# Causal attention: the diagonal mask of the row maxima added by VectorE and not by TensorE

### What is the reference?

```python
scores = jnp.einsum('bhqd,bhkd->bhqk', q, k) / jnp.sqrt(jnp.float32(HEAD_DIM))
causal = jnp.tril(jnp.ones((S, S), dtype=bool))
scores = jnp.where(causal, scores, -jnp.inf)
attn = jax.nn.softmax(scores, axis=-1)   # subtracts each row's maximum
ctx = jnp.einsum('bhqk,bhkd->bhqd', attn, v)
```

### What does the change do?

TensorE's mask matmuls and the selection matrix go, and the four score tiles are plain matmuls. On VectorE a diagonal bank's one reduction over 512 columns becomes four `tensor_tensor_reduce` of 128 columns: each adds the mask, now float32 in SBUF, to a tile, writes the masked tile to SBUF and puts its maximum where it is wanted. A one-column memset takes the wait for both banks of a pair ahead of the first. Both attentions use it.

```diff
--- before.py
+++ after.py
@@ -592,6 +592,8 @@
         cut = [sb(f"cut{i}", [P, ROWG, PARTS, SLOTS * 4], BF16) for i in range(2)]
         zero = sb("zero", [P, ROWG, SLOTS * 4], F32)
         rest = sb("rest", [P, ROWG, SLOTS * 4], F32)
+        masked = sb("masked", [P, ROWG, CH], F32)
+        pause = sb("pause", [P, 1], F32)
         mrow = [sb(f"mrow{i}", [MPARTS, P], BF16) for i in range(2)]
         oT = [sb(f"oT{i}", [P, CH], F32) for i in range(2)]
         st = [ps(f"st{i}", [P, ROWG, CH]) for i in range(2)]
@@ -777,10 +779,8 @@
                 what, half, i, s = STEPS[step]
                 q, kk, first = qL[par], kL[par], half * CH
                 rows = [slice(64 * r, 64 * r + LROWS) for r in range(ROWG)]
-                all64 = [slice(64 * r, 64 * r + 64) for r in range(ROWG)]
                 out = [ring[(bank + r) % RING] for r in range(ROWG)]
                 tiles = [o[:].rearrange("p (t k) -> p t k", t=4) for o in out]
-                mask = [k["mask"][a, :].unsqueeze(1) for a in all64]
 
                 def free(r):
                     if not (isinstance(at, int) and at + r < RING):
@@ -810,19 +810,13 @@
                                          kk[rows[r], s, first:first + 3 * P], start=True,
                                          stop=True).then_inc(ring_ready, 1)
                 else:
-                    for r in range(ROWG):
-                        free(r)
-                        nc.tensor.matmul(tiles[r], k["pick"][all64[r], 0, :], mask[r].broadcast_to([64, 4, P]),
-                                         start=True, stop=False, skip_group_check=True)
-                    for r in range(ROWG):
-                        nc.tensor.matmul(tiles[r][:, :, 64:P], k["pick"][all64[r], 1, :],
-                                         mask[r][:, :, 0:64].broadcast_to([64, 4, 64]),
-                                         start=False, stop=False, skip_group_check=True)
                     for b, t in enumerate(POSITIONS):
                         for r in range(ROWG):
+                            if b == 0:
+                                free(r)
                             mm = nc.tensor.matmul(tiles[r][:, b, :], q[rows[r], half, s, t * P:(t + 1) * P],
                                                   kk[rows[r], s, first + t * P:first + (t + 1) * P],
-                                                  start=False, stop=True, skip_group_check=True)
+                                                  start=True, stop=True)
                             if b == len(POSITIONS) - 1:
                                 mm.then_inc(ring_ready, 1)
 
@@ -916,19 +910,29 @@
             def row_max(n, at, bank):
                 what, half, i, s = STEPS[n // ROWG]
                 r = n % ROWG
+                to = ways[half]
+                if what == "diagonal":
+                    if r == 0:
+
+                        dve.wait_ge(ring_free, at)
+                        dve.wait_ge(ring_ready, at + ROWG)
+                        nc.vector.memset(pause[:], 0.0).then_inc(ways_set, 1)
+                    for b in range(len(POSITIONS)):
+                        cols = slice(b * P, (b + 1) * P)
+                        made = nc.vector.tensor_tensor_reduce(
+                            masked[:, r, cols], ring[bank][:, cols], k["mask"][:], 1.0, NEG, ALU.add, ALU.max,
+                            to[:, r, s, b, BY_DIAGONAL:BY_DIAGONAL + 1])
+                    made.then_inc(ring_free, 1)
+                    return
                 dve.wait_ge(ring_ready, at + 1)
-                to = ways[half]
                 if what == "past":
                     dst, src = to[:, r, s, POSITIONS.index(i), BY_PAST:BY_PAST + 1], ring[bank][:]
                 elif what == "across":
                     dst, src = to[:, r, :, POSITIONS.index(2), 0], ring[bank][:].rearrange("p (s k) -> p s k", s=SLOTS)
                 else:
                     src = ring[bank][:].rearrange("p (t k) -> p t k", t=4)
-                    if what == "diagonal":
-                        dst = to[:, r, s, :, BY_DIAGONAL]
-                    else:
-                        last = POSITIONS.index(1) * WAYS + WAYS - 1
-                        dst = to[:, r, s, :, :].rearrange("p i w -> p (i w)")[:, last:last + 4]
+                    last = POSITIONS.index(1) * WAYS + WAYS - 1
+                    dst = to[:, r, s, :, :].rearrange("p i w -> p (i w)")[:, last:last + 4]
                 nc.vector.tensor_reduce(dst, src, AX.X, ALU.max).then_inc(ring_free, 1)
 
             def join_max(half, seen):
@@ -1422,8 +1426,7 @@
-        pick = sb("pick", [P, 2, P], BF16)
-        mask, mask_high = sb("mask", [P, P], BF16), sb("mask_high", [P, P], BF16)
+        mask = sb("mask", [P, P])
...
@@ -1528,17 +1529,7 @@
                 nc.gpsimd.affine_select(out=mask[:], in_=mask[:], compare_op=ALU.is_ge, fill=NEG, base=0,
                                         pattern=[[-1, P]], channel_multiplier=1).then_inc(c0, 1)
-                nc.gpsimd.affine_select(out=mask_high[:], in_=mask_high[:], compare_op=ALU.is_ge, fill=NEG, base=-64,
-                                        pattern=[[-1, P]], channel_multiplier=1).then_inc(c0, 1)
...
```

More of the change, by code:

```diff
@@ L1477, in hybrid_block @@
         put = [ctx.enter_context(nc.semaphore(f"put{i}")) for i in range(UNROLL)]
-        consts = {"ident": ident, "ident_bf": ident_bf, "mask": mask, "pick": pick, "earlier": earlier, "all_ones": all_ones,
+        consts = {"ident": ident, "ident_bf": ident_bf, "mask": mask, "earlier": earlier, "all_ones": all_ones,
                   "count_up": count_up, "by_tile": by_tile, "count_up_bf": count_up_bf,
@@ L1510, in _ @@
                 nc.gpsimd.memset(ident[:], 0.0)
-                nc.gpsimd.memset(mask[:], 0.0)
-                nc.gpsimd.memset(mask_high[:], 0.0)
-                nc.gpsimd.memset(pick[:], 0.0).then_inc(c0, 1)
+                nc.gpsimd.memset(mask[:], 0.0).then_inc(c0, 1)
                 for dst, step, n, base, by_row in ((count_up, 1, P, 0, 0), (by_tile, P, TILES, 0, 0),
@@ L1530, in _ @@
                                         pattern=[[-1, P]], channel_multiplier=1).then_inc(c0, 1)
-                nc.gpsimd.affine_select(out=mask_high[:], in_=mask_high[:], compare_op=ALU.is_ge, fill=NEG, base=-64,
-                                        pattern=[[-1, P]], channel_multiplier=1).then_inc(c0, 1)
[L1533 to L1541, removed]
+                pool.wait_ge(c0, 3)
                 nc.gpsimd.tensor_copy(ident_bf[:], ident[:]).then_inc(c0, 1)
```

### What did one profiled run look like?

One profiled execution on the slowest core, in us unless ns is written; L12 is line 12 of the kernel. 1 busy time (PEld: TensorE's weight loads), 2 busy tenths in 40 slices (PEclk: granted clock), 3 DMA queues, 4 the chain that ended last, 5 costly groups with the idle time before them and its releaser, 6 DMA issues. The chain is left out here.

```text
span 1701.3 us, 40162 instructions
## 1 busy us (share of the span) xinstructions
PE 1414.2 (83%) x12204; PEld 753.7 (44%) x12205; DVE 1137.5 (67%) x2703; ACT 865.4 (51%) x1382; POOL 639.6 (38%) x988
## 2 busy tenths in 40 slices
PE   4569999999997658899486899999999956599882
PEld 2323333333332537787432333333333326387772
DVE  7668888888882872222285888888888748622224
ACT  2307777777775013333253377777777740233333
POOL 3302322223221217777443122322222223277774
PEclk9759999999998558999755699999999985599996
DMA  4952222221213201111368122121222132011116
GB/s 149 306 204 66 66 67 61 75 61 61 75 54 104 64 13 46 50 51 51 88 224 288 33 74 64 61 74 58 72 61 67 44 102 76 10 49 51 49 51 162
DMA packets 146063, 143.86 MB, mean 85 GB/s; under 512 B 21136, under 2 KB 130896, under 8 KB 145744
## 3 DMA queue, kind: packets, MB, share of 16 engines
q1 hardware_dynamic: 135952, 123.89, 24.0%
q0 software_dynamic: 9216, 18.89, 4.0%
q10 hardware_dynamic: 832, 0.33, 0.1%
HBM read 71.47 MB, written 70.78 MB: 84 GB/s over the span
## 5 line engine op out<-in xcount | busy, mean ns | idle before, releaser
L932 DVE TENSOR_REDUCE ab_ways<-ab_ring 128x1 f32<-128x512 f32 (+2 forms) x576 | 363.9, 686 | 50.6 <-PE ab_ring L823 29.9
L932 DVE TENSOR_REDUCE aa_ways<-aa_ring 128x1 f32<-128x512 f32 (+2 forms) x576 | 363.8, 686 | 50.5 <-PE aa_ring L823 30.0
L761 ACT ACTIVATE aa_prob<-aa_st 128x1024 f32<-128x1024 f32 (+3 forms) x384 | 296.0, 809 | 90.9 <-PE aa_st L852 85.6
L761 ACT ACTIVATE ab_prob<-ab_st 128x1024 f32<-128x1024 f32 (+3 forms) x384 | 296.2, 809 | 89.8 <-PE ab_st L852 84.3
L725 POOL TENSOR_SCALAR_AFFINE_SELECT ab_prob<-ab_prob 128x512 f32<-128x512 f32 x128 | 81.2, 634 | 297.8 <-ACT ab_prob L761 297.8
L725 POOL TENSOR_SCALAR_AFFINE_SELECT aa_prob<-aa_prob 128x512 f32<-128x512 f32 x128 | 81.2, 634 | 297.4 <-ACT aa_prob L761 297.4
L870 PE MATMUL aa_pv<-aa_prob,v 128*32 128x512 f32 (+3 forms) x1536 | 164.3, 500 | 1.4 <-POOL aa_prob L725 1.0
L870 PE MATMUL ab_pv<-ab_prob,v 128*32 128x512 f32 (+3 forms) x1536 | 164.3, 500 | 1.4 <-POOL ab_prob L725 1.0
L848 PE MATMUL ab_st<-qL,kL 48*128 48x512 bf16 (+3 forms) x768 | 131.1, 331 | 1.7 <-ACT ab_prob L761 1.1
L848 PE MATMUL aa_st<-qL,kL 48*128 48x512 bf16 (+3 forms) x768 | 130.8, 330 | 1.5 <-ACT aa_prob L761 1.1
L852 PE MATMUL ab_st<-qS,kS 48*128 48x512 bf16 (+3 forms) x768 | 130.8, 326 | 0.0
(11 more groups left out here) (314 smaller groups left out, 2445.6 us busy)
## 6 DMA issues: line engine op xcount, KB each, us to landing
qL<-qL_parts SPq DMA_DIRECT2D x128, 96.0 KB
kL<-kL_parts SPq DMA_DIRECT2D x128, 96.0 KB
attention_rows<-aa_oT SPq DMA_DIRECT2D x32, 256.0 KB, 2.0
attention_rows<-ab_oT SPq DMA_DIRECT2D x32, 256.0 KB, 2.0
qS<-qS_parts SPq DMA_DIRECT2D x128, 48.0 KB
kS<-kS_parts SPq DMA_DIRECT2D x128, 48.0 KB
w<-in_w SPq DMA_DIRECT2D x2, 2048.0 KB, 11.9
xnT<-attention_rows SPq DMA_DIRECT2D x8, 512.0 KB, 6.2
```

Of the source, the lines that this page charges most:

```text
L761: nc.scalar.activation(prob[u % PBUF][:, ROWG * x:ROWG * (x + 1), 0:n], st[bank][:, :, 0:n], ACT.Exp, scale=SCALE).then_inc(st_free, 1)
L932: nc.vector.tensor_reduce(dst, src, AX.X, ALU.max).then_inc(ring_free, 1)
```

### How fast was the old version?

| | |
|---|---|
| time, median of 3 runs | 1704.51 us (1702.31 to 1704.57) |
| profiled execution, its own time | 1703.06 us |
| its span | 1701.3 us |
| TensorE busy | 1414.2 us (83%) |
| VectorE busy | 1137.5 us (67%) |
| ScalarE busy | 865.4 us (51%) |
| GpSimd busy | 639.6 us (38%) |

### What was expected?

VectorE was taken to set the pace of the attention loops after the change; 3.7 + 0.4 - 0.8 = 3.3 us a group, over 32 groups 106 us, gave 1810 us, range 1755 to 1875.

### Did it help?

The kernel now needs 1.3% more time.

The changed kernel took 1725.6 us, median of 4 runs (1725.19 to 1726.41), against 1703.41 us for the kernel before (median of 4, one more run than in the table above): a ratio of 1.0131, 95% interval [1.0115, 1.0147]. It is slower by 22 us, where 1810 us (1755 to 1875) was predicted. The interval lies above 1, so the loss is clear of noise, but it is under 2%.

A forecast was written before the change was run, and what follows sets the result against it.

The forecast's parts named there:

- the price of the masked instruction: Diagonal banks on VectorE: each 128-column instruction takes 0.275 us, a bank 1.10 us, 0.46 more, 3.7 us a group.
- the upper price: VectorE's masked instruction priced like the two-source add, 10.6/32 = 0.331 us each, for a loss of about 160 us.
- the prediction's own sum: Attention loops: 3.3 us a group, 106 us over 32 groups; with 0.219 us an instruction about 48 us.
- The term that was about right: VectorE's waits for the diagonal matmuls: under half of 30.0 us a layer goes with the masks, 0.8 us a group.
- The other side: Faster, chance 0.04: VectorE's consecutive instructions overlap to about a quarter of 0.640 us, TensorE sheds 1.5 us a group, 1660 us.

### Why was the prediction right in its direction and wrong in its size?

**What happened.** The change takes matmuls off TensorE and puts more time on VectorE, in two loops where both engines are near their limit. With the mask matmuls gone alone, the kernel took 1672.68 us against 1698.56 for the kernel before on the same chip, 25.9 us less; with VectorE's four masked instructions a bank put in alone, 1742.39 us, 43.8 us more. The sum of the two, +17.9, is near the 22 us measured for both together; the remaining 4 us are within the noise (each ratio has an interval of about 3 us to either side). So the main cause of the slowdown is VectorE's longer time on the diagonal banks, which outweighs by 18 us what the masks gave back. Leaving out one of the four masked instructions, 54 us of VectorE's work, confirms it: that kernel took 1680.58 us, 39 us or 2.29% less than the changed one.

**Neither engine sets the pace alone.** The first layer's loop, from its first exponential to its last bank maximum, in four kernels: before, the change, the masks gone alone, VectorE's part alone.

```profile
core 0: us, PE busy (x) PEld busy (x) DVE busy (x) ACT busy (x) POOL busy (x), PEclk, DMA share, GB/s
121.20:517.10 395.90, 389.98 (x4218) 144.69 (x4213) 347.44 (x572) 298.52 (x420) 106.92 (x255) 0.99 0.23 70
...
120.00:529.70 409.70, 384.11 (x3988) 135.00 (x3989) 377.15 (x1484) 298.41 (x421) 107.06 (x255) 0.98 0.22 68
...
118.10:505.50 387.40, 373.98 (x3978) 133.21 (x3974) 347.37 (x571) 295.91 (x420) 106.39 (x255) 0.98 0.23 73
...
122.70:539.30 416.60, 402.89 (x4226) 147.96 (x4225) 375.92 (x1484) 299.40 (x420) 106.57 (x255) 0.99 0.21 66
```

Before, TensorE is busy 389.98 of 395.90 us and VectorE 347.44, so TensorE looks like the limit, and work added to VectorE might look free. It is not: with VectorE's part alone, VectorE's busy time rises by 28.5 us, TensorE's matmuls are the same, and the loop is 20.7 us longer. Nor is TensorE hidden behind VectorE: with the masks gone alone VectorE's busy time is the same, and the loop is 8.5 us shorter. Each engine's work shows in part. TensorE fills three banks that VectorE empties, and this handing over probably ties them; the number of banks was not varied, so that is argued and not shown.

In VectorE's own time the loss divides like this. Before, the maxima of one layer had 50.5 us of idle time in front of them; after, 32.7 us. Its busy time on the page rose by 29.8 us a layer. Busy time less waits saved, 29.8 - 17.8, is 12.0 us a layer, and 11.1 were measured. That is a division of the loss, and not a proof that VectorE caused it, since every engine's busy and idle time add up to the whole; the proof is in the runs above.

**The step that failed: the price of the masked instruction.** The prediction gave VectorE 4.1 us more a group (16 groups a layer, two layers): four instructions of 0.275 us a bank in place of one of 0.640, and 0.4 us for memsets. The 0.275 was halfway between two rows of other 128x128 work, statistics (0.219) and a scaled two-source add (0.331), each by busy time over count. Measured were 29.8/16 = 1.9 us a group, so the term was 2.2 us a group too large, 72 us of the 84 by which the prediction missed. Most of this, 55 us, is the price: by the same measure the instruction costs 113.3/512 = 0.221 us (0.054 less, four times a bank, 8 banks in each of 32 groups). Inside a pair it starts every 0.211 us, because it begins 0.076 us before the last one ends (287 ns long).

The row that set the upper price was misread. Most of its 32 adds do not stand in a row, as VectorE's timeline before shows:

```profile
842.39 1.14 DVE L305 SCALAR_TENSOR_TENSOR x<-pb_y,gate,x 128x128 f32<-128x128 f32 x4 [17.85 <-POOL x L298]
843.56 0.87 DVE L202 BATCH_NORM_STATS2 pb_stats<-x 128x6 f32<-128x128 f32 x4
...
846.57 0.34 DVE L305 SCALAR_TENSOR_TENSOR x<-pb_y,gate,x 128x128 f32<-128x128 f32 x1
846.83 0.15 DVE L222 TENSOR_TENSOR pb_w<-pb_rstd 128x4 f32<-128x4 f32 x1
846.90 0.35 DVE L305 SCALAR_TENSOR_TENSOR x<-pb_y,gate,x 128x128 f32<-128x128 f32 x1
```

Where four adds do follow each other they take 1.14 us, 0.285 each and not 0.331; the later ones alternate with small instructions, so that nearly all of their 0.348 us counts. Four statistics take 0.87 us, 0.218 each, almost what the masked instruction costs. Even with that price the prediction's own sum gives 48 us of loss and not 22. The memset lasts 59 ns and not up to 0.16 us, and the waits gave back more than was put down, as told below.

The Trainium skill, "VectorE: DVE Perf Modes", section "Two Vector instructions with no wait between them", says that an operation which also writes its accumulator is two instructions. The trace agrees: 512 masked rows and 512 accumulator reads a layer. It shows beside this that the reads are hidden: each lasts 83 ns and starts together with the next masked instruction.

**The term that was about right.** Taking the masks away was put at 0.8 us a group, as somewhat under half of VectorE's 30.0 us of waits for the diagonal matmuls. Alone it brought 25.9/32 = 0.81 us. That the figure is met so closely is partly luck: these waits fell by 15.9 us a layer, over half, and others rose, so that 11.0 us or 0.7 a group were left. In the change itself the waits fell by 17.8/16 = 1.1 us a group, 10 us more in all than was put down.

**What was not seen.** Ahead of each diagonal pair the memset waits until VectorE's own earlier work is complete, which guards the reuse of the masked tiles. With two places for those tiles and no such wait the kernel took 1707.5 us, a ratio of 1.0061 in place of 1.0131: about 12 us, around half of the net loss, are this wait. It ends the overlap: where one pair follows another, 0.49 us lie between the last instruction of the one and the first of the next in 56 of 64 places, against 0.22 in 34 of 64 without the wait. The prediction had no term for it, and by luck it moved the result towards the forecast; without it the miss would be larger. The Trainium skill, same page, section "The DRAIN you can't avoid", reports copies that took the same time with a semaphore after each as with one after the last. That is not what this wait shows, and the measurement decides here. What the memset and its wait for both banks cost was not measured by itself; a kernel with them and with this wait, but with three masked instructions of four a bank, was 8 us slower than the one with the old reduction and no masks.

**The other side.** The way to a faster kernel was named as instructions that overlap down to their columns, about 0.16 us each, with 1660 us. They do overlap, but not so far: a bank takes 113.3/128 = 0.885 us in place of 0.640. With one instruction of the four left out, the kernel took 0.9902 of the time before. The sign hung on that one quarter of the diagonal work. The 1660 us also took for granted that all of TensorE's saving, 1.5 us a group, shows in the time. With the masks gone alone TensorE's busy time did fall by 44.0 us, 1.4 a group, but the kernel gained 25.9.

### What carries over to other kernels?

Price a short instruction by what it adds in a row (busy time over count), not by how long it lasts; look in the timeline first whether the row chosen as its model really stands in a row. When work moves between two engines that are both near their limit, neither's busy share says what the move costs: put each half in alone, and take both prices. Look for waits of an engine on its own earlier results: here one cost the overlap of its instructions, and a second buffer made it needless.

### What did the runs show of the hardware?

The masked add with maximum, 128 columns from PSUM and SBUF in float32, lasts 285 to 293 ns and follows itself every 0.211 us; its accumulator read of 83 ns runs beside the next instruction. A wait on VectorE's own completion between two of them stretched 0.22 us to 0.49 us in 56 of 64 places, and cost about 12 us over the kernel.
